# Weighted-sum steps of a fused convolution-attention kernel issued in pairs

## The diff under test

The eleven steps of a block are issued after tiles 11, 17, 23, 29 and 35 in pairs, and the eleventh after tile 39 (tile numbers from 32 on lie in the next block). Before, one step came after each of tiles 8, 11, 14, ..., 35, and the eleventh after 39. Nothing else is touched.

```diff
         STEPS = -(-MT // 3)
-        AFTER_STEP = [8 + 3 * s for s in range(STEPS - 1)] + [MT + 7]
+        STEPS_AFTER = {11: (0, 1), 17: (2, 3), 23: (4, 5), 29: (6, 7), MT + 3: (8, 9), MT + 7: (10,)}
         AFTER_LAST_SUM = 4
         AFTER_COPY = 9
         AFTER_OUT, AFTER_NORM, AFTER_BACK, AFTER_ADD = 11, 12, 14, 15
@@
-                    if g >= 1 and t + MT in AFTER_STEP:
-                        weighted_sum(g - 1, AFTER_STEP.index(t + MT))
-                    if t in AFTER_STEP:
-                        weighted_sum(g, AFTER_STEP.index(t))
+                    if g >= 1:
+                        for s in STEPS_AFTER.get(t + MT, ()):
+                            weighted_sum(g - 1, s)
+                    for s in STEPS_AFTER.get(t, ()):
+                        weighted_sum(g, s)
@@
-            for s in range(STEPS):
-                if AFTER_STEP[s] >= MT:
-                    weighted_sum(BLOCKS - 1, s)
+            for t in sorted(STEPS_AFTER):
+                if t >= MT:
+                    for s in STEPS_AFTER[t]:
+                        weighted_sum(BLOCKS - 1, s)
```

## The program it belongs to

```python
# per image: x is 64 channels x 4096 positions, Wg/Wt/Wp give 32 channels
g_x     = _proj(x, Wg, bg).transpose(0, 2, 1)      # 4096 x 32
theta_x = _proj(x, Wt, bt).transpose(0, 2, 1)      # 4096 x 32
phi_x   = _proj(x, Wp, bp)                         # 32 x 4096
f = jnp.einsum('bnd,bdm->bnm', theta_x, phi_x)     # 4096 x 4096
f_div_C = jax.nn.softmax(f, axis=-1)
y = jnp.einsum('bnm,bmd->bnd', f_div_C, g_x)
W_y = jnp.einsum('od,bdhw->bohw', Ww, y) + bw[None, :, None, None]
return W_y + x
```

## Where the time went without the edit

| what | value |
|---|---|
| time, median of 3 runs | 731.16 us |
| lowest and highest run | 731.12 and 732.43 us |
| span of the profiled execution, slowest core | 728.7 us |
| PE busy | 666.2 us (91%) |
| VectorE busy | 538.4 us (74%) |
| GpSimd busy | 489.0 us (67%) |
| ScalarE busy | 366.1 us (50%) |
| share of PE in the chain that ended last | 75% |
| row-maximum reductions on VectorE (L893) | 512 of 685 ns |
| PE idle for `sum_last`, 200 to 725 us | 2.8 us in 9 waits |

### Its profile

One profiled execution on the slowest core, in us unless ns is written; L12 is line 12 of the kernel. 1 busy time (PEld: TensorE's weight loads), 2 busy tenths in 40 slices (PEclk: granted clock), 3 DMA queues, 4 the chain that ended last, 5 costly groups with the idle time before them and its releaser, 6 DMA issues.

```text
span 728.7 us, 11261 instructions; the slowest of 8 cores (727.0 to 728.7 us)
## 1 busy us (share of the span) xinstructions
PE 666.2 (91%) x4288; PEld 337.2 (46%) x4288; DVE 538.4 (74%) x799; ACT 366.1 (50%) x651; POOL 489.0 (67%) x238
## 2 busy tenths in 40 slices
PE   4997888655799999999999999999999999999996
PEld 1334252534475444545454445444545454444532
DVE  3299999988878677776777777777677676777644
ACT  2321311343134656565765656555565555656673
POOL 4009576597954777767677676877777787877820
PEclk9999998976767999999999999999999999999998
DMA  6321000000000000000000000000000000000000
GB/s 162 73 63 36 1 1 2 1 1 1 0 1 0 1 5 5 8 0 9 1 8 1 8 8 1 9 1 8 1 8 8 1 9 1 9 7 2 8 8 8
DMA packets 4788, 8.80 MB, mean 12 GB/s; under 512 B 1024, under 2 KB 1408, under 8 KB 4736
## 3 DMA queue, kind: packets, MB, share of 16 engines
q1 hardware_dynamic: 3584, 6.97, 4.0%
q10 hardware_dynamic: 1152, 1.13, 0.7%
HBM read 5.99 MB, written 2.10 MB: 11 GB/s over the span
## 4 chain that ended last, share of the span: by engine, by line
PE 75%; DVE 15%; issue 3%; ACT 3%; POOL 2%; DMA 1%; POOLq 0%; SPq 0%; DVEq 0%; ACTq 0%
PE ps L742 23%; PE ps L792 19%; PE ps L706 16%; DVE prod L313 6%; PE ps L469 5%; DVE av L362 2%; PE ps L752 2%; PE ps L715 2%; POOL acc L452 2%; ACT prob L848 2%; PE ps L61 2%; PE ps L70 2%; PE ps L759 1%; DMA xw<-in_x 1%; PE ps L498 1%
## 5 line engine op out<-in xcount | busy, mean ns | idle before, releaser
L893 DVE TENSOR_REDUCE tmax<-ps 128x1 f32<-128x512 f32 x512 | 329.4, 685 | 129.4 <-PE ps L706 125.9
L848 ACT ACTIVATE prob<-ps 128x512 f32<-128x512 f32 x512 | 276.5, 599 | 185.1 <-PE ps L792 184.1
L683 POOL TENSOR_TENSOR sums<-prob 128x1024 f32<-128x1024 f32 x75 | 180.3, 2404 | 107.7 <-ACT prob L848 96.5
L792 PE MATMUL ps<-th,ph 97*128 97x512 f32 x512 | 222.0, 441 | 0.3 <-ACT prob L848 0.3
L706 PE MATMUL ps<-ph,th 96*128 96x512 f32 x512 | 212.8, 419 | 6.0 <-DVE av L362 3.4
L742 PE MATMUL ps<-prob,gt 128*32 128x512 f32 x1024 | 186.0, 604 | 3.3 <-DVE sum_last L907 2.8
L686 POOL TENSOR_TENSOR sums<-sums,prob 128x1024 f32<-128x1024 f32 x75 | 178.1, 2374 | 13.3 <-ACT prob L848 4.1
L792 PEld LDWEIGHTS ps<-th,ph 97*128 97x128 f32 x512 | 96.4, 190 | 132.5 <-ACT prob L848 103.0
L745 PE MATMUL ps<-sums,ones 128*32 128x512 f32 x256 | 133.6, 604 | 0.0
L706 PEld LDWEIGHTS ps<-ph,th 96*128 96x128 f32 x512 | 100.9, 198 | 26.5 <-issue 7.3
L452 POOL TENSOR_TENSOR acc<-acc,av 128x512 f32<-128x512 f32 x56 | 90.3, 1612 | 8.0
(11 more groups left out here) (70 smaller groups left out, 501.2 us busy)
## 6 DMA issues: line engine op xcount, KB each, us to landing
xw<-in_x SPq DMA_DIRECT2D x16, 297.0 KB, 4.8
out_dram<-osb SPq DMA_DIRECT2D x16, 128.0 KB, 2.2
headsum_sel<-in_headsum_sel ACTq DMA_DIRECT2D x1, 544.0 KB, 9.4
weights<-in_weights ACTq DMA_DIRECT2D x1, 256.0 KB, 3.2
w_proj<-in_w_proj ACTq DMA_DIRECT2D x1, 128.0 KB, 9.7
ident<-in_ident ACTq DMA_DIRECT2D x1, 64.0 KB, 10.4
bias_g<-in_bias_g ACTq DMA_DIRECT2D x1, 64.0 KB, 9.7
w_out<-in_w_out ACTq DMA_DIRECT2D x1, 32.5 KB, 10.3
```

The costliest lines, as they stand in the source:

```text
L683: nc.gpsimd.tensor_tensor(sums[:, d], a, b, ALU.add).then_inc(four_added, 1)
L792: nc.tensor.matmul(ps[:, n % SCORE_BANKS, :], ph[j][0:KR + 1, t * P:(t + 1) * P], th[j][0:KR + 1, cols], start=True, stop=True).then_inc(s ...
L848: nc.scalar.activation(prob[:, prob_slot(g, t), :], ps[:, (MT * g + t) % SCORE_BANKS, :], ACT.Exp).then_inc(exp_done, 1)
L893: nc.vector.tensor_reduce(tmax[:, m % 2, k % 4, k // 4:k // 4 + 1], ps[:, max_bank("slot", n), :], AX_X, ALU.max).then_inc(max_free, 1)
```

## A guess before measuring

PE was taken to set the end, hardly ever idle from 200 to 715 us. From 731.2 us, 22 saved by pairs, 9 lost at the transposes and 2 in bursts gave 720 us, range 713 to 727.

## Measured

Change in run time: +0.36%.

The paired kernel takes 734.29 us, median of 5 runs, against 731.16 us; the ratio is 1.0036 with an interval of 1.0021 to 1.0051. It is slower by about 3 us, where 11 us less were forecast. One of the five runs of each kernel was about 65 us longer, with the cores of one die at a lower granted clock; the ratio is formed from the others.

A forecast was written before the change was run, and what follows sets the result against it.

The forecast's parts named there:

- PE bounds the stage, and each pair saves one change between full and column-tiled matmuls: On PE, all blocks: a second step right behind the first saves 0.28 us, 79 pairs, 22 us gained.
- Without the step before the transposes PE waits 0.6 us for the normalised block: At the transposes after the output projection: PE idles about 0.6 us in each of 15 blocks, 9 us lost.
- The bursts of six outrun VectorE only in some groups: Six tile pairs in a row just fit VectorE's three banks, except beside its other work in some groups; 2 us lost.
- The last block was taken to gain like the others: Last block: its pairs counted among the 79 at 0.28 us each, less one because steps 8 and 9 were already adjacent.
- GpSimd keeps its pace: GpSimd's waits are on the second step of each pair, whose place stays; no time was added for it.
- The way to slower: Bursts of six outrun VectorE in every group: 0.5 us idle PE in some 62 groups, 31 us, ending at 749; chance 0.07.

## Afterwards

### Why the prediction was wrong

The main cause of the measured outcome: pairing saves PE about 1.55 us a block, 22 us in the fourteen blocks whose scores alternate with row-maximum tiles, and PE's new waits on VectorE in the same blocks give the 22 us back. The last block, where PE isn't alone in setting the pace, gains nothing and loses about 2 us on ScalarE. From the first output projection to the last the paired kernel takes 458.7 us against 456.2. The steps of the forecast, each in turn:

- **PE bounds the stage, and each pair saves one change between full and column-tiled matmuls, 0.28 us, 22 us in all.** Right, and a little small: two adjacent steps cost 2.03 us against 2 x 1.18 us, 0.33 us less for that pair and 0.32 in the mean; the step that stood at the transposes cost 1.09 us, so its pair saves 0.23. Wrong is only that all 79 pairs count: those of the last block save nothing. With the row-maximum reductions cut to half their columns in both kernels (half of the maxima's input left out), pairs took 707.7 us and single steps 720.4. The Trainium skill, TensorEngine Tiling (Array Packing), Key Properties, says that changing the tiling mode drains TensorE. The trace agrees in kind, with 0.32 us into a step and 0.54 us out of one where neighbours of a kind start 0.24 and 0.43 to 0.45 us apart.
- **Without the step before the transposes PE waits 0.6 us for the normalised block, 9 us in all.** The size was right (0.55 us start to start, in 14 blocks, 8 us), but it was treated as a price of its own. With the transposes moved two tiles later the wait vanished and the kernel took 732.3 us, only 2 us less: 0.45 us a block came back as a wait for the bank of the row-maximum tile 16. It is one shortage of VectorE's time inside a burst, seen at different instructions.
- **The bursts of six outrun VectorE only in some groups: 2 us in all.** This is the step that failed: the term of 2 us measured 14. A burst with nothing but its six reductions nearly fits and costs 0.14 us (one in an earlier block, two in a later one, about 3 us in all); VectorE's other work was named but not added up. In seven earlier blocks the lower part of phi (0.75 us), queued after tile 30, held PE up 0.9 us at tile 34, 6 us in all: moving it, and nothing else, to where PE computes a double step gave 727.7 us, over 6 us less. The row-of-maxima matmul (L715) needs a bank that VectorE frees only after three reductions and the final maximum, all since the last double step, and starts 0.28 us late in an earlier and 0.41 us in a later block, read from the two traces: about 5 us. With the reductions halved this wait is gone.
- **The last block was taken to gain like the others.** It has no row-maximum tiles between its scores, so they outrun ScalarE's exponentials of about 0.5 us, and ScalarE then idles 1.46 us through each double step. With its single steps put back alone the kernel took 731.5 us, 2.8 us less by the medians, 1.9 us of it seen between the output projections.
- **GpSimd keeps its pace.** Right: PE's only wait that touches its sums, the one for `sum_last`, is 2.6 us against 2.8.
- **The way to slower** was named rightly (bursts outrun VectorE), but priced as 0.5 us in every group, 749 us. The true waits are two or three a block of 0.3 to 0.9 us each and one or two of 0.14 us, and that is enough for 734.

The sum for a later block, by start distances on PE: four pairs save 0.32 us each and one 0.23, 1.5 us in all; the waits cost 1.25 (0.56 for the normalised block, 0.41 for the row of maxima, 2 x 0.14 in the clean bursts). The net is 0.26 us less; measured 0.27 less. For an earlier block the waits come to 1.88 us (0.56, 0.28, 0.9 at tile 34, 0.14) against about 1.55 us saved, and it is 0.32 us longer. The Trainium skill, TensorEngine Tiling (Array Packing), PSUM Bottleneck, says that after a speed-up by tiling the copies out of PSUM may become the bottleneck. Here the speed-up comes from fewer changes of mode and the readers are reductions, and the trace goes the same way: PE's busy time fell by 12 us and VectorE's share of the chain that ended last rose from 15% to 20%.

What stays open: the wait at L715 was read from traces but not removed by itself; it did vanish with the halved reductions (0.33 us from the tile before it, against 0.73). The 0.14 us of a clean burst vanished with them in the later blocks, but no rows show which instruction PE waits for there. Of the 0.95 us lost in the distance ahead of the last, 0.56 is the wait for the normalised block, 0.14 a clean burst, and 0.2 came back with the single steps; the pairs in it should have saved some 0.5 us on top, and where that went isn't shown. The two edits that paid, the lower part of phi one tile earlier and single steps in the last block, weren't run together.

### What to carry to other kernels

- Grouping work on the bounding engine saves its changeovers, but the work between the groups becomes a burst, and the engines that empty its banks must keep up inside the burst, with the few banks they have, not only on average. VectorE was 73% busy here and still the limit for a microsecond at a time.
- Add up the consumer's queue for each burst, with everything that stands in it, and put the odd operations where the producer does something else. Moving one 0.75 us operation by one tile was worth over 6 us; moving five at once without adding up the next burst was worth 3.4 us (728.0 against 731.5, both with single steps in the last block).
- A wait on a shared queue isn't a price that can be taken away singly: ask which instruction waits next.

### What the runs showed of the hardware

- A step of four column-tiled matmuls right behind another starts 0.43 us after the last pass, less than the 0.45 us between the two passes of the first step; so a pair saves 0.32 to 0.33 us and not only the 0.28 us of its changeovers.
- Halving a reduction's columns (512 to 256) took it from 684 to 422 ns, so a part of it doesn't scale with the columns: 2 x 422 - 684 = 160 ns, an estimate from the two means.
- With single steps that cut gained 10.7 us, mostly ahead of the first output projection: that starts at 257.3 us instead of 265.8 us, and a block is only 0.07 to 0.25 us shorter. From 150 to 200 us, where the first reductions stand in VectorE's queue, VectorE is busy 44.0 of 50 us in the kernel before.
